# Token normalisation of the expert half: one VectorE pass per 128 tokens in place of two GpSimd steps over 512

## The diff under test

`subtract_mean` and `divide` of GpSimd are taken out. VectorE gets `normalize`: four `tensor_scalar` instructions per group, each on 128 tokens, that subtract the mean and multiply by `rstd`. In the loop it stands after the fourth scaled hidden tile (`e == 3`), ahead of `whole_weights`; for the first two groups it stands in the last two iterations of attention. GpSimd keeps `rstd`.

```diff
-            def subtract_mean(it, u):
-                nc.gpsimd.tensor_tensor(xn[:, u % 2, :, :], xres[:, bass.ds(it * (2 * COLS) + u * COLS, COLS), :],
-                                        moments[:, :, 0:1].broadcast_to([P, COLS, P]), ALU.subtract).then_inc(norm2_step, 1)
-            def divide(it, u):
-                pool.wait_ge(norm2_step, after(it, u, 2, 2))
-                nc.gpsimd.tensor_tensor(xn[:, u % 2, :, :], xn[:, u % 2, :, :], wide(rstd[:, :]), ALU.mult).then_inc(tn_ready, 1)
...
-                    if e == 1 and span.next2:
-                        pool.wait_ge(xt_ready, after(it, u, 1, 1))
-                        subtract_mean(it, u + 2)
-                    if e == 3 and span.next2:
-                        divide(it, u + 2)
...
+            def normalize(it, u):
+                dve.wait_ge(norm2_step, after(it, u, 1, 1))
+                for c in range(COLS):
+                    last = nc.vector.tensor_scalar(xn[:, u % 2, c, :], xres[:, bass.ds(it * (2 * COLS) + (u * COLS + c), 1), :],
+                                                   moments[:, c, 0:1], rstd[:, c:c + 1], ALU.subtract, ALU.mult)
+                last.then_inc(tn_ready, 1)
...
                     split_w2()
+                    normalize(0, 0)
...
                     tokens_lo(0, 0)
+                    normalize(0, 1)
...
-                        dve.wait_ge(norm2_step, after(it, u + 2, 2, 2))
+                        dve.wait_ge(tn_ready, after(it, u + 2, 1, 1))
...
+                    if e == 3 and span.next2:
+                        dve.wait_ge(xt_ready, after(it, u, 1, 1))
+                        normalize(it, u + 2)
...
-            dve.wait_ge(norm2_step, 4)
+            dve.wait_ge(tn_ready, 2)
```

More of the change, by code:

```diff
@@ L493, in _ @@
                 inverse_deviation(0, u)
-                subtract_mean(0, u)
-                divide(0, u)
                 if u == 0:
```

## What the kernel has to compute

```python
def _ln_t(v, eps=1e-05):
    m = jnp.mean(v, axis=-1, keepdims=True)
    s = jnp.var(v, axis=-1, keepdims=True)
    return (v - m) / jnp.sqrt(s + eps)
...
x = x + _L0_conv_ref(_ln_c(x), ...)          # attention
t = _to_tokens(x)
t = t + _L0_ffn_ref(_ln_t(t), ...)           # experts on the normalised tokens
# _L0_ffn_ref: out = tokens + sum over e of combine[:, e] * (gelu(tokens @ w1[e] + b1[e]) @ w2[e] + b2[e])
```

## Where the time went without the edit

| what | value |
|---|---|
| median of 3 runs | 1025.1 us (1025.06 to 1026.04) |
| the profiled execution | 1025.31 us, span 1023.5 us, granted clock 0.993 |
| busy over the span | PE 977.2 us, VectorE 794.2 us, ScalarE 753.9 us, GpSimd 600.9 us |
| 640 to 940 us, in the expert half | PE 293.69, VectorE 248.39, ScalarE 236.62, GpSimd 256.50 of 300 us; granted clock 1.00 |
| first low part of two groups in a row | 802.89 and 816.64 us, so 13.75 us for a group |

### Profiler output for the unedited kernel

One profiled execution on the slowest core, in us unless ns is written; L12 is line 12 of the kernel. 1 busy time (PEld: TensorE's weight loads), 2 busy tenths in 40 slices (PEclk: granted clock), 3 DMA queues, 4 the chain that ended last, 5 costly groups with the idle time before them and its releaser, 6 DMA issues.

```text
span 1023.5 us, 27940 instructions
## 1 busy us (share of the span) xinstructions
PE 977.2 (95%) x8961; PEld 762.8 (75%) x8961; DVE 794.2 (78%) x2194; ACT 753.9 (74%) x1379; POOL 600.9 (59%) x530
## 2 busy tenths in 40 slices
PE   3799999999999999999998799999999999999998
PEld 2577777777777777777776577777787777778776
DVE  5487877778778777787876688888888888888885
ACT  2476777777877777777776577778777777877776
POOL 5343443435252534344332388898888889888885
PEclk9799999999999999999999999999999999999999
DMA  3644444443535353544442256555555655555663
GB/s 88 153 101 119 103 113 114 103 123 93 133 97 128 94 124 93 123 101 115 112 97 64 89 183 192 168 176 181 175 175 191 190 170 174 184 172 174 192 193 118
DMA packets 69330, 140.53 MB, mean 137 GB/s; under 512 B 12275, under 2 KB 19123, under 8 KB 69299
## 3 DMA queue, kind: packets, MB, share of 16 engines
q1 hardware_dynamic: 68592, 139.94, 49.3%
q10 hardware_dynamic: 704, 0.20, 0.1%
HBM read 79.52 MB, written 9.96 MB: 87 GB/s over the span
## 4 chain that ended last, share of the span: by engine, by line
PE 48%; issue 20%; POOL 19%; SPq 5%; DMA 3%; ACT 2%; DVE 2%; POOLq 1%; DVEq 0%
POOL scaled_lo L473 9%; PE bank L1047 7%; PE bank L1096 6%; PE bank L1087 5%; PE bank L1079 5%; PE bank L1048 5%; PE bank L1049 5%; PE bank L1113 5%; SPq L272 5%; PE bank L1099 5%; POOL gate_exp L466 3%; POOL xn L455 3%; POOL xn L460 3%; PE bank L1309 2%; PE bank L1053 2%
## 5 line engine op out<-in xcount | busy, mean ns | idle before, releaser
L473 POOL TENSOR_TENSOR scaled_lo<-scaled_h,scaled_hi 128x512 fp32r<-128x512 f32 x192 | 245.4, 1292 | 78.9 <-ACT scaled_hi L639 78.5
L651 ACT ACTIVATE bank<-bank,b_col 128x512 f32<-128x512 f32 x256 | 168.6, 659 | 73.7 <-PE bank L1049 70.5
L408 POOL TENSOR_TENSOR rstd<-var_eps,pow_half 128x4 f32<-128x4 f32 x32 | 32.6, 1018 | 292.5 <-DVE var_eps L718 292.5
L1047 PE MATMUL bank<-t_hi,w_hi 128*128 128x512 f32 x448 | 194.0, 433 | 4.3 <-DVE t_lo L731 2.9
L1049 PE MATMUL bank<-t_hi,w_lo 128*128 128x512 f32 x448 | 178.4, 398 | 0.0
L1048 PE MATMUL bank<-t_lo,w_hi 128*128 128x512 f32 x448 | 177.9, 397 | 0.0
L743 DVE TENSOR_REDUCE row_max<-bank 128x8 bf16<-128x1024 f32 x128 | 155.8, 1217 | 25.1 <-PE bank L1079 25.0
L993 DVE TENSOR_TENSOR scaled_h<-bank,spread 128x512 f32<-128x512 f32 x192 | 132.1, 688 | 46.2 <-ACT bank L651 36.0
L551 ACT ACTIVATE prob<-bank 128x1024 f32<-128x1024 f32 x128 | 130.9, 1023 | 35.0 <-PE bank L1087 34.8
L737 DVE TENSOR_TENSOR qk_parts<-bank,qk_parts 128x512 bf16<-128x512 f32 x128 | 88.2, 689 | 78.1 <-ACT qk_parts L528 78.0
L528 ACT ACTIVATE qk_parts<-bank 128x512 bf16<-128x512 f32 x128 | 76.5, 598 | 84.5 <-PE bank L1049 81.0
(11 more groups left out here) (117 smaller groups left out, 2103.4 us busy)
## 6 DMA issues: line engine op xcount, KB each, us to landing
spread<-comb_rows SPq DMA_DIRECT2D x128, 512.0 KB, 5.9
stack<-qk_parts SPq DMA_DIRECT2D x384, 128.0 KB, 2.4
xres<-in_x_dram SPq DMA_DIRECT2D x32, 256.0 KB, 2.9
out_dram<-result SPq DMA_DIRECT2D x32, 256.0 KB, 7.3
comb_t<-comb_rows SPq DMA_DIRECT2D x64, 32.0 KB, 2.7
stack<-max_t SPq DMA_DIRECT2D x64, 4.0 KB
comb_rows<-comb_parts SPq DMA_DIRECT2D x32, 32.0 KB, 1.5
w_raw<-in_L_ffn_w_dram SPq DMA_DIRECT2D x1, 512.0 KB
```

The lines of the kernel that those rows point to most:

```text
L473: nc.gpsimd.tensor_tensor(scaled_lo[:, e % RING_H, :], scaled_h[:, e % RING_H, :], scaled_hi[:, e % RING_H, :].bitcast(F32), ALU.subtract) ...
L651: nc.scalar.activation(hidden(e), hidden(e), ACT.Gelu, bias=b1_col[:, e:e + 1]).then_inc(act_ready, 1)
L1047: nc.tensor.matmul(dst, lhs_hi, rhs_hi, start=True, stop=False)
```

## Forecast, written ahead of the run

PE was taken to set the pace in the expert half. From 1025.1 us, 13 us gained on PE's wait and 1.5 us lost in the first two groups gave 1013.6 us, range 1010 to 1019 us.

## Measured

Change in run time: +5.5%.

The changed kernel takes 1082.0 us (median of 4 runs, 1080.3 to 1082.82), the kernel before 1025.3 us beside it: ratio 1.055, 95% interval 1.0531 to 1.0568. It is 57 us slower.

The account below looks back on a forecast made before the run.

Parts of the forecast that it names:

- the price of the four normalising instructions: Expert half, VectorE ahead of the fifth scaled tile: four instructions like attention's first normalisation take 1.1 us per group.
- The gain: Expert half: PE's wait for GpSimd's multiplication, 0.46 us in 30 of 32 groups, goes whole; 13.8 us, counted as 13.
- VectorE's idle time ahead of the next three scaled tiles: Ahead of the fifth, sixth and seventh tile, 1.29 us idle together; uses up the 1.1 us delay by the seventh.
- The 1.5 us lost in the first two groups: Near the end of attention, normalisation on VectorE waits for `rstd`: up to 1.1 us each, some hidden, say 1.5 lost.
- The way to a slower kernel that was named: Expert loop: late routing weights pass 1.1 less 0.46 us into each group, 19 us, so 1044 us; slower given 0.06.

## Review

### Why the prediction was wrong

The prediction was 1013.6 us, faster; the changed kernel takes 1082.0 us, slower than the 1025.3 us before. The step that failed is the price of the four normalising instructions, put at 1.1 us per group. The main cause: VectorE's four `tensor_scalar` instructions per group, fp32 from SBUF to SBUF, wait for the GpSimd instructions that run beside them. They take 3.24 us per group (97.2 us over the 30 groups of the loop) and not 1.1 us, and VectorE, busy 276 of 300 us, falls behind and sets the pace. With the factor `rstd` read from PSUM as a second input, and GpSimd left as it was, the four took 1.11 us and the kernel 1015.69 us; with the instructions unchanged and GpSimd made to wait during them, the mean of one from 640 to 940 us fell from 865 to 371 ns and the kernel took 1017.39 us.

Point by point:

- **The gain, PE's wait of 0.46 us per group for GpSimd's late multiplication: right, a little small.** With the factor in PSUM the interval between groups falls from 13.75 to 13.24 us, 0.51 us, and over the 30 intervals the loop from 413.26 to 397.56 us: 15.7 us where 13 were counted.
- **The price, 1.1 us for the four instructions: the step that failed.** The mean of 342 ns for one came from the first normalisation of attention, 8.8 to 9.9 us into the kernel, when GpSimd had just ended its `rstd` and stood idle. In the loop GpSimd runs low parts of 1.29 us nearly back to back at that place. The row had the right instruction with another neighbour. What the wait looks like in the trace of the changed kernel: an instruction of 0.34 us that lasts 1.36 us, beside a GpSimd instruction of 1.29 us; 2.36 us beside one of 2.38 us; 1.29 us beside one of 1.27 us. The Trainium skill's page "SBUF — State Buffer", section "Who interferes with whom", states that `tensor_scalar` can enter a mode that uses the port pair VectorE shares with GpSimd, that the pair is locked for a whole instruction, and that the later of the two blocks. The lengths here agree, a mean of 865 ns as changed against 371 ns for the same instruction with GpSimd made to wait; which of the two engines came first can't always be read off the start times (826.96 us on VectorE, which was held, beside 826.99 us on GpSimd).
- **VectorE's idle time ahead of the next three scaled tiles takes up the delay: without harm at 1.1 us, wrong at 3.24.** With 1.11 us PE was busy 300.00 of 300 us at full clock, so the delay didn't reach it. That it was used up by the seventh tile is not borne out: in that run no wait of VectorE for ScalarE's result ahead of a scaled tile is left from 640 to 940 us. With 3.24 us the split of the tokens that the router needs, near the end of VectorE's list, came too late: PE waited 1.32 us ahead of the router at 848.81 us, and 30 such waits from 584 us on come to 33.2 us. PE's matmuls then started 0.43 us apart instead of 0.23, at a granted clock of 0.50, for some microseconds in about every second group: the long intervals of 16.04 us have a granted clock of 0.89, the short ones of 14.87 us one of 1.00. Why only every second group drops is not shown. The clock was not in the prediction at all; by the difference of 1.17 us in the 16 long intervals it holds about 19 of the 50.58 us that the loop lost, an estimate from the intervals, with no run that varied the clock alone.
- **The 1.5 us lost in the first two groups, normalised at the end of attention: mis-sized; it is 6.5 to 7 us.** With these two alone back on GpSimd the changed kernel took 1075.53 us, and the kernel with the PSUM factor 1009.02 in place of 1015.69 us. The first of them holds VectorE for 3.13 us, 2.36 of them in one instruction beside GpSimd's low part of the second weights; PE waits 3.66 us for the gated values behind it, and its granted clock is 0.50 from 555 to 560 us, where the kernel before has 1.00. No run kept these two on VectorE without that wait, so what they would cost at 1.1 us each is not shown.
- **The way to a slower kernel that was named, routing weights and their transfers reaching the next group too late (1044 us):** the direction came out, the mechanism did not. PE waited for VectorE's own token split. VectorE waited for the spread weights once from 584 us on, 1.4 us in the first group, as in the kernel before (1.3 us). The 19 us given for it were a sum for 1.1 us of delay.

The sum as measured: 6.95 us more up to the second group's token split (the passage from attention to the experts), 50.58 in the 30 intervals of the loop, 0.43 less at the end, 57.1 in all. With the wait gone from the loop alone, the loop gave 15.7 us and the passage still took 6.7, which comes near the 1015.69 us measured. That this lies inside the range forecast, 1010 to 1019 us, is in part luck: the gain was 2.7 us larger than counted, the loss in the passage 5.2 us larger.

### What to carry to other kernels

A duration is read together with what the neighbour engine does at that moment: an fp32 `tensor_scalar` of VectorE from SBUF to SBUF, such as these, must be priced with GpSimd busy if GpSimd will be busy there. When work goes from GpSimd to VectorE while GpSimd keeps other work, try a form that reads one operand from PSUM, or put a wait on GpSimd so that the two don't meet; here either was worth over 60 us beside the changed kernel (1015.69 and 1017.39 against 1082.0 us). An instruction that is suddenly several times as long, with no idle time before it, can hold a wait inside it.

### What was not expected of the hardware

The wait seems to work the other way round as well, and was to be seen before the change: in the kernel before, GpSimd's multiplication at 550.16 us took 1.49 us in place of 1.04, beside a VectorE copy of the second weights from SBUF to SBUF that had begun at 550.06 us; with GpSimd's steps for the first two groups put back into the changed kernel it took 1.52 us there. No run moved that copy, so this is read from the traces alone. The timelines of GpSimd and of VectorE of the kernel before:

```profile
550.16 1.49 POOL L460 TENSOR_TENSOR xn<-xn,rstd 128x512 f32<-128x512 f32 x1
...
565.56 1.04 POOL L460 TENSOR_TENSOR xn<-xn,rstd 128x512 f32<-128x512 f32 x1
```

```profile
550.06 0.69 DVE L864 CAST w_hi<-wqkvg 128x1024 fp32r<-128x1024 f32 x1 [2.09 <-DMA stack<-qk_parts]
```

Not every VectorE instruction that reads SBUF was held: in the changed kernel the statistics of the tokens, read from the same tile as the normalisation, took 275 ns each from 640 to 940 us, beside 279 ns in the first 20 us of the kernel; the two at 823.69 us took 0.48 us together, under a GpSimd instruction of 1.29 us that had begun at 823.58 us. And the form that was held brought nothing at this size: four `tensor_scalar` instructions of 128 columns took 1.1 us with GpSimd idle, four `scalar_tensor_tensor` instructions with a PSUM operand 1.11 us with GpSimd busy.
